# A transformer layer in fp32 split products: the attention loop turned into an unrolled pipeline over units of four heads

**Profile.** One profiled execution on the slowest core, in us unless ns is written; L12 is line 12 of the kernel. 1 busy time (PEld: TensorE's weight loads), 2 busy tenths in 40 slices (PEclk: granted clock), 3 DMA queues, 4 the chain that ended last, 5 costly groups with the idle time before them and its releaser, 6 DMA issues.

```text
span 792.6 us, 13381 instructions
## 1 busy us (share of the span) xinstructions
PE 734.8 (93%) x4112; PEld 627.2 (79%) x4112; DVE 629.0 (79%) x1706; ACT 423.0 (53%) x1087; POOL 291.2 (37%) x256
## 2 busy tenths in 40 slices
PE   7978999998999999998999899998999899969978
PEld 6867788887788788887788788887788788858756
DVE  6789987699777997699777997699768996696763
ACT  3566764385545764386445764376446763353320
POOL 6422652247201742246202741255202740322620
PEclk8999999999999999999999999999999999999989
DMA  6010101001100101011100101010100110020011
GB/s 236 28 41 14 55 28 40 14 15 67 40 0 13 53 26 40 13 38 42 40 13 0 53 26 40 13 53 26 40 13 0 40 41 1 1 81 26 1 41 67
DMA packets 15147, 28.08 MB, mean 35 GB/s; under 512 B 1808, under 2 KB 2064, under 8 KB 14992
## 3 DMA queue, kind: packets, MB, share of 16 engines
q1 hardware_dynamic: 15120, 27.75, 10.7%
HBM read 25.64 MB, written 2.10 MB: 35 GB/s over the span
## 4 chain that ended last, share of the span: by engine, by line
PE 37%; DVE 34%; ACT 14%; issue 12%; ACTq 1%; DMA 1%; DVEq 0%; SPq 0%; POOL 0%
PE ob L386 6%; PE ob L388 6%; PE ob L387 6%; DVE probs L1006 6%; ACT probs L699 5%; DVE rope_cos L1037 5%; DVE probs L982 4%; ACT rope_sin L693 4%; DVE shift L992 3%; DVE rope_sin L1026 3%; PE pj L386 3%; PE pj L387 2%; PE pj L388 2%; PE ob L446 2%; DVE oT_lo L1048 2%
## 5 line engine op out<-in xcount | busy, mean ns | idle before, releaser
L699 ACT ACTIVATE probs<-probs,shift 128x256 f32<-128x256 f32 (+1 forms) x256 | 120.9, 475 | 153.7 <-DVE shift L992 153.1
L882 POOL TENSOR_TENSOR wq_lo<-wq_raw,wq_hi 128x512 fp32r<-128x512 f32 x32 | 55.5, 1735 | 309.1 <-ACT wq_hi L693 309.1
L386 PE MATMUL pj<-xT_hi,wq_hi 128*128 128x512 f32 x256 | 105.5, 412 | 2.3 <-POOL wq_lo L882 2.3
L386 PE MATMUL ob<-wo_hi,oT_hi 128*128 128x512 f32 x240 | 95.8, 399 | 6.8 <-DVE oT_lo L1048 6.1
L388 PE MATMUL pj<-xT_hi,wq_lo 128*128 128x512 f32 x256 | 100.3, 392 | 0.0
L387 PE MATMUL pj<-xT_lo,wq_hi 128*128 128x512 f32 x256 | 100.0, 391 | 0.0
L388 PE MATMUL ob<-wo_hi,oT_lo 128*128 128x512 f32 x240 | 93.7, 390 | 0.0
L387 PE MATMUL ob<-wo_lo,oT_hi 128*128 128x512 f32 x240 | 93.5, 390 | 0.0
L693 ACT ACTIVATE rope_sin<-pj 64x512 f32<-64x512 f32 x128 | 75.9, 593 | 27.2 <-PE pj L388 25.3
L982 DVE CUSTOM_DVE_ANT_0 probs<-sc,band_sb 128x256 f32<-128x256 f32 (+1 forms) x256 | 89.2, 385 | 0.3 <-issue 0.3
L1063 DVE TENSOR_TENSOR resid<-ob,resid 128x512 f32<-128x512 f32 x60 | 41.2, 687 | 53.3 <-PE ob L388 52.7
(11 more groups left out here) (176 smaller groups left out, 1961.9 us busy)
## 6 DMA issues: line engine op xcount, KB each, us to landing
wq_raw<-in_wq SPq DMA_DIRECT2D x32, 256.0 KB, 2.6
wo_raw<-in_wo SPq DMA_DIRECT2D x32, 256.0 KB, 2.8
resid<-in_x SPq DMA_DIRECT2D x8, 256.0 KB, 5.1
wk_raw<-in_wk SPq DMA_DIRECT2D x8, 256.0 KB, 3.4
wv_raw<-in_wv SPq DMA_DIRECT2D x8, 256.0 KB, 2.9
layer_out<-k_rot SPq DMA_DIRECT2D x8, 256.0 KB, 2.0
probs<-in_w_base SPq DMA_DIRECT2D x1, 1024.0 KB, 4.9
ag_sb<-in_a_gate SPq DMA_DIRECT2D x1, 274.0 KB, 5.4
```

The source lines that it names most:

```text
L386: nc.tensor.matmul(bank_cols, lhs[0], rhs[0], start=start, stop=False)
L699: last = nc.scalar.activation(s, s, ACT.Exp, bias=shift[:, j % 2, b:b + 1], scale=SM_SCALE, accum_out=row_sum[:, j % 2, b:b + 1])
L882: nc.gpsimd.tensor_tensor(lo, raw, hi.bitcast(F32), ALU.subtract).then_inc(lo_ready, 1)
```

**Timings so far.**

| what | value |
|---|---|
| time, median of three runs | 796.75 us (796.75 to 798.64) |
| profiled execution, first to last instruction | 792.6 us |
| TensorE matmul busy, instructions | 734.8 us (93%), 4112 |
| VectorE busy, instructions | 629.0 us (79%), 1706 |
| ScalarE busy, instructions | 423.0 us (53%), 1087 |
| GpSimd busy, instructions | 291.2 us (37%), 256 |
| TensorE busy from 120 to 620 us | 479.4 of 500 us |
| TensorE busy from 720 to 760 us | 32.98 of 40 us |
| mean granted TensorE clock | 0.989 |

**Computes.**

```python
B, S, HIDDEN, HEADS, KV_HEADS, HEAD_DIM, WINDOW = 2, 512, 512, 32, 8, 128, 128
# attention on layernorm(x)
q, k, v = rope(x @ wq), rope(x @ wk), x @ wv        # 32, 8 and 8 heads of 128
scores = einsum('bqhgd,bshd->bhgqs', q, k) * HEAD_DIM ** -0.5
allowed = (j <= i) & (j > i - WINDOW)               # a band of 128 keys
attn = softmax(where(allowed, scores, neg))
x = x + einsum('bhgqs,bshd->bqhgd', attn, v).reshape(B, S, 4096) @ wo
# ffn on layernorm(x)
gate = softmax(xf @ W_gate.T); thr = sigmoid(xf @ W_thr + b_thr) * 0.125
w = relu-like selection of gate - thr, divided by its sum    # 8 experts
x = x + xf @ W_base.T + b_base + 2.0 * einsum('ner,ne,eor->no', xf @ A_w.T, w, B_w)
```

**Change tried.** The loop over groups becomes a straight program of 64 slots, each one head of one batch row, and five slots behind them. A unit is four heads of one batch row. In slot s TensorE projects the queries of s+1, transposes the probabilities of one query block (128 queries) of all four heads of the unit before, takes the scores of s, projects the output of the block of slot s-5 and multiplies P times V for the block of s-4 in 512 columns (four heads side by side). Values are projected with the activations as the stationary operand, two groups at once in 256 columns, so they come out with keys on partitions. Keys are multiplied by minus the softmax scale, so the row minimum goes straight to the exponential. Two of the four query blocks are normalised on ScalarE, two on GpSimd. One ring of four raw buffers serves all weights.

```diff
+UNITS = KV_HEADS * BATCH
+SLOTS = UNITS * PER_GROUP
+TAIL = 5
+RAW = 4
+RING = 6
...
+def side_projections(s):
+    u, j = unit_of(s), s % PER_GROUP
+    if j == 1 and u + 1 < UNITS:
+        return [("k", u + 1)]
+    if j in (0, 2) and group_of(u) % 2 == 0:
+        return [("v", (u, j // 2))]
+    return []
...
+            def load_weight(at):
+                kind, n, _ = WEIGHTS[at]
+                src = w_base[:, n * HIDDEN:(n + 1) * HIDDEN] if kind == "wb" else \
+                    {"wq": wq, "wk": wk, "wv": wv, "wo": wo}[kind][n]
+                wait(sp, w_lo_ready, at - RAW + 1)
+                sp.dma_start(raw[:, at % RAW, :], src).then_inc(w_in[at % RAW], 16)
...
-            def probs_v(g, j, t):
-                use = pv_use(g, j, t)
-                wait(pe, trans_taken, trans_use(g, j, t, 1) + 1)
-                wait(pe, o_taken, use - 1)
-                for i, (kb, slot) in enumerate(((0, 0), (2, 4), (1, 2))):
-                    v = slice((t * QB + kb) * P, (t * QB + kb + 1) * P)
-                    pc = slice(slot * P, (slot + 2) * P)
-                    q0 = min(kb, QB - 2) * P
-                    o = o_bank[t][:, q0:q0 + 2 * P]
-                    for n, (a, b) in enumerate(((v_hi, pT_hi), (v_hi, pT_lo), (v_lo, pT_hi))):
-                        nc.tensor.matmul(o, a[:, v], b[:, t, pc], start=(i == 0 and n == 0), stop=False,
-                                         skip_group_check=True)
-                mm = nc.tensor.matmul(o_bank[t][:, (QB - 1) * P:], v_last[:, t, :],
-                                      pT_last[:, t, :], start=False, stop=True, skip_group_check=True)
-                mm.then_inc(o_done, 1)
+            def probs_v(at):
+                w, i = divmod(at, QB)
+                t, g = batch_of(w), group_of(w)
+                mine = slice(g % 2 * D, (g % 2 + 1) * D)
+                wait(pe, oT_lo_ready, at)
+                pe.wait_ge(proj_taken, TURN["v", (g // 2 * 4 + t, i // 2)] + 1)
+                pe.wait_ge(low_taken, at + 1)
+                v = (v_hi[:, t, i, mine], v_lo[:, t, i, mine])
+                mm = three(pv_bank[:, :], v, (low_hi[:, :], low_lo[:, :]), True, i == 0)
+                if i:
+                    pe.wait_ge(up_taken, upper_before(at + 1))
+                    v = (v_hi[:, t, i - 1, mine], v_lo[:, t, i - 1, mine])
+                    mm = three(pv_bank[:, :], v, (up_hi[:, :], up_lo[:, :]), False, True)
+                mm.then_inc(pv_done, 1)
...
+            def project_values(u, part):
+                n = TURN["v", (u, part)]
+                pe.wait_ge(w_lo_ready, NTH["wv", group_of(u) + 1] + 1)
+                if u == 1:
+                    pe.wait_ge(xT_lo_ready, BLOCKS)
+                wait(pe, proj_taken, n - 1)
+                for a in range(2):
+                    b = batch_of(u) * QB + 2 * part + a
+                    for c in range(KT):
+                        mm = three(pj_bank[n % 2][:, a * 2 * D:(a + 1) * 2 * D],
+                                   (xT_hi[:, c, tok(b)], xT_lo[:, c, tok(b)]),
+                                   (wv_hi[:, :, tok(c)], wv_lo[:, :, tok(c)]), c == 0, c == KT - 1)
+                mm.then_inc(proj_done, 1)
...
+            def transpose_probs(at):
+                w, i = divmod(at, QB)
+                pe.wait_ge(probs_a_ready if i < 2 else probs_b_ready, (w + 1) * PER_GROUP)
+                wait(pe, low_taken, at)
+                for h in range(PER_GROUP):
+                    own = slice(0, P) if i == 0 else slice(P, 2 * P)
+                    mm = nc.tensor.transpose(tl_bank[:, tok(h)], probs[:, w % 2, i, h, own], eye_sb[:, :])
+                mm.then_inc(low_done, 1)
+                if i == 0:
+                    return
+                wait(pe, up_taken, upper_before(at))
+                for h in range(PER_GROUP):
+                    mm = nc.tensor.transpose(tu_bank[:, tok(h)], probs[:, w % 2, i, h, 0:P], eye_sb[:, :])
+                mm.then_inc(up_done, 1)
...
+            def out_projection(at):
+                w, i = divmod(at, QB)
+                g = group_of(w)
+                pe.wait_ge(oT_lo_ready, at + 1)
+                wait(pe, resid_added, at)
+                for h in range(PER_GROUP):
+                    n = g * PER_GROUP + h
+                    if batch_of(w) == 0 and i == 0:
+                        pe.wait_ge(w_lo_ready, NTH["wo", n] + 1)
+                    mm = three(ob_bank[:, :], (oT_hi[:, at % 2, tok(h)], oT_lo[:, at % 2, tok(h)]),
+                               (wo_hi[:, n % RING, :], wo_lo[:, n % RING, :]), h == 0, h == PER_GROUP - 1)
+                mm.then_inc(out_done, 1)
...
+            for s in range(SLOTS + TAIL):
+                if s + 1 < SLOTS:
+                    project_heads("q", s + 1)
+                if 4 <= s < SLOTS + 4:
+                    transpose_probs(s - 4)
+                if s < SLOTS:
+                    scores(s)
+                if s >= 5:
+                    out_projection(s - 5)
+                if 4 <= s < SLOTS + 4:
+                    probs_v(s - 4)
+                if s < SLOTS:
+                    for kind, number in side_projections(s):
+                        if kind == "k":
+                            project_heads("k", number)
+                        else:
+                            project_values(*number)
+                if SLOTS <= s < SLOTS + 4:
+                    down_and_gate(s - SLOTS)
+                if SLOTS - 2 <= s < SLOTS + 4:
+                    transpose_y(s - SLOTS + 2)
...
+            def k_swap(u):
+                src = pj_bank[TURN["k", u] % 2]
+                act.wait_ge(proj_done, TURN["k", u] + 1)
+                wait(act, k_added, u)
+                nc.scalar.activation(k_sin[0:half, :], src[half:D, :], ACT.Copy, scale=-SM_SCALE)
+                nc.scalar.activation(k_sin[half:D, :], src[0:half, :], ACT.Copy, scale=-SM_SCALE)\
+                    .then_inc(k_swapped, 1)
...
+            def normalise(s):
+                u, j = unit_of(s), s % PER_GROUP
+                act.wait_ge(inv_ready, s + 1)
+                for i in range(2):
+                    e = probs[:, u % 2, i, j, 0:P if i == 0 else 2 * P]
+                    last = nc.scalar.activation(e, e, ACT.Copy, scale=inv_sum[:, s % SMALL, i:i + 1])
+                last.then_inc(probs_a_ready, 1)
...
+            def pT_split(at):
+                act.wait_ge(low_done, at + 1)
+                wait(act, pv_done, at)
+                copy(low_hi[:, :], tl_bank[:, :]).then_inc(low_hi_ready, 1)
+                if at % QB:
+                    act.wait_ge(up_done, upper_before(at + 1))
+                    copy(up_hi[:, :], tu_bank[:, :]).then_inc(up_hi_ready, 1)
...
+            for s in range(SLOTS + TAIL):
+                if s >= 5:
+                    o_split(s - 5)
+                if 0 < s <= SLOTS:
+                    for kind, number in side_projections(s - 1):
+                        if kind == "k":
+                            k_swap(number)
+                        else:
+                            v_split(*number)
+                    normalise(s - 1)
+                if SLOTS - 1 <= s:
+                    y_split(s - SLOTS + 1)
+                if s + 1 < SLOTS:
+                    swap(s + 1)
+                for at, _, _ in weights_at(s):
+                    weight_split(at)
+                if 4 <= s < SLOTS + 4:
+                    pT_split(s - 4)
+                if s < SLOTS:
+                    exp_pair(s, 0)
+                    exp_pair(s, 1)
+                if s + 1 < SLOTS:
+                    q_split(s + 1)
+                if 0 < s < SLOTS:
+                    for kind, number in side_projections(s - 1):
+                        if kind == "k":
+                            k_split(number)
...
+            def normalise(s):
+                u, j = unit_of(s), s % PER_GROUP
+                pool.wait_ge(inv_ready, s + 1)
+                e = probs[:, u % 2, 2:4, j, :]
+                inv = inv_sum[:, s % SMALL, 2:4].unsqueeze(2).to_broadcast([P, 2, 2 * P])
+                nc.gpsimd.tensor_tensor(e, e, inv, ALU.mult).then_inc(probs_b_ready, 1)
...
+            def mask_pair(s, p):
+                u, j = unit_of(s), s % PER_GROUP
+                dve.wait_ge(scores_done, 2 * s + p + 1)
+                for i in (2 * p, 2 * p + 1):
+                    w = P if i == 0 else 2 * P
+                    c0 = (i % 2) * 2 * P
+                    last = nc.vector.tensor_tensor_reduce(
+                        out=probs[:, u % 2, i, j, 0:w], in0=sc_bank[p][:, c0:c0 + w], in1=band_sb[:, 2 * P - w:2 * P],
+                        scale=1.0, scalar=HIGHEST, op0=ALU.add, op1=ALU.min, accum_out=row_min[:, s % SMALL, i:i + 1])
+                last.then_inc(scores_masked, 1)
...
+            def inverse(s):
+                dve.wait_ge(exp_done, 2 * s + 2)
+                nc.vector.reciprocal(inv_sum[:, s % SMALL, :], row_sum[:, s % SMALL, :]).then_inc(inv_ready, 1)
...
```

**Predicted.** The prediction took TensorE, by its issue time plus waits, to bound the kernel. From 797 us it took 15 us of issue and 30 us of waiting, filling and draining included, giving about 752 us, range 728 to 785 us.

**Effect.** The edit saved 6.7% of the run time.

The changed kernel takes 743.86 us (median of four runs, 743.02 to 744.07), 0.9334 of the time before (95% interval 0.9321 to 0.9347): 53 us less. The profiled execution spans 742.3 us.

The account below looks back on a forecast made before the run.

Parts of the forecast that it names:

- TensorE bounds the kernel, so that a shorter program shortens the time: Whole kernel: TensorE, busy 734.8 of 792.6 us and working in order, sets the time by issue time plus waits.
- VectorE is no rival, as it loses work: VectorE in the changed kernel: loses the normalising, shifts and value copies, so doesn't bound it; no separate chance given.
- Waits: 30 us expected to go: TensorE's 58 us of idle time: about 30 us goes, with four slots between scores and P times V.
- Filling and draining: Both ends of the deeper pipeline: gives some time back, already counted inside the 30 us.
- The reason given for the bank waits, a spot that the new order doesn't have: Key and value projections: 17.5 us waiting for VectorE to free a projection bank, in a spot the new order lacks.
- Issue time: 15 us forecast: TensorE's program: 15 us of issue goes, from P times V, values without transposes and fewer precision changes together.
- The values: Value projections: 64 transposes, 6 us, go; 2 us is given back as the projection runs in 256 columns.
- The 11 us for fewer steps from full-precision to split matmuls: Full-precision work ahead of ordinary matmuls: 64 places instead of 32 x 6, 128 x 0.09 = 11 us less.
- the last block's own product: Full-precision part of P times V before: counted as 4 x 0.14 us per unit of four heads.
- P times V in 512 columns instead of 256 is worth little: P times V per unit of four heads: 4.9 us becomes 4.8 us, nearly no gain by itself.
- ScalarE at 490 us: ScalarE: 128 normalising passes add 60 us to 423 us, roughly 490 us, 7.7 us of a 10 us slot, below TensorE.
- The slot of 11 us that would have made the kernel slower: In-order ScalarE queue holds up transposes or next query: slot 11 us, not 10; about 815 us; chance of slower 0.10.

**Why the prediction was right, and which steps of it were not.**

The main cause of the 53 us is that TensorE stopped waiting. A group of four heads and both batch rows takes 88.35 us before and 81.63 us after, 8 x 6.72 = 54 us. Of the 6.72 us, 3.7 us are waits that the trace lists, nearly all for VectorE, 1.4 us are short ones that it doesn't, 1.3 us are a shorter TensorE program, and 0.3 us stays unassigned. Before, the chain that ended last ran 37% through TensorE, 34% through VectorE and 14% through ScalarE; after, 86% through TensorE.

- **The total**, 752 us forecast, is 8 us above the measured 743.9 us, inside the range of 728 to 785 us.
- **TensorE bounds the kernel, so that a shorter program shortens the time: this step failed for the kernel before.** The prediction took busy 93% for the bound. With the last block's full-precision product left out, the kernel before lost 1.8 us of TensorE work a group and got only 0.41 us shorter, 791.4 us in all, while the listed waits grew from 3.95 to 4.85 us. A chain that passed between VectorE, ScalarE and TensorE set the period with it. In the changed kernel the step holds: P times V made 0.47 us longer a group lengthened the group by 0.65 us.
- **VectorE is no rival, as it loses work: true after.** In the changed kernel, 128 normalising passes put back on VectorE made a group only 0.54 us longer (751.9 us in all), since VectorE idles 2 us a slot there. In the old order VectorE's work did count: with the normalising of one batch row moved from VectorE to ScalarE, and nothing else, the kernel before took 780.5 us, 16 us less. How much of the whole gain the lighter VectorE makes is not shown by this.
- **Waits: 30 us expected to go, about 41 us went in the groups** (8 x 5.1). The listed ones fell from 54.5 to 26.4 us over the whole span, as forecast; the term was too small by the short waits that no list names, 8 x 1.4 = 11 us. Filling and draining gave back 1 to 4 us: 54 us in the steady stretch, 50.3 us between the two spans, 52.9 us between the two times.
- **The reason given for the bank waits, a spot that the new order doesn't have, was not it by itself.** The two waits per group were those of the value projections alone, not of the keys as well. With both value projections put behind each other in the changed kernel, a group took 81.60 us and no such wait returned. In the kernel before, holding GpSimd's key rotation until VectorE had normalised cut four passes from 3.79 to 1.07 us, yet removed one of the two waits and brought 5 us (792.0 us): the other wait grew, as the chain behind it stayed.
- **Issue time: 15 us forecast, about 10 us measured, and that close partly by luck.** The values came out as forecast: the 64 transposes took 0.79 us a group, 6 us, and their projection in 256 columns gives back 2 us (48 steps take 5.74 us a group; the 24 steps of 512 columns before cost 24 x 0.227 = 5.45 us where none follows a wait). The 11 us for fewer steps from full-precision to split matmuls don't exist as a cost of the step: with twice as many of them the changed kernel's group took 81.62 us. What went in their place is the last block's own product, which the prediction priced at 0.14 us a pair: 64 pairs at 0.14 us and 0.09 us behind each, 15 us, of which the 512 columns give back 8 us (72 x 0.119 us a group became 9.54 us).
- **P times V in 512 columns instead of 256 is worth little: right.** Split into 256 columns again it takes 10.01 us a group instead of 9.54 us, 4 us in all; that kernel took 751.0 us.
- **ScalarE at 490 us: right**, 478.3 us. The slot of 11 us that would have made the kernel slower did not come: a slot takes 81.63 / 8 = 10.2 us, and ScalarE is busy 64% of the span.
- **The straight program** in place of the loop was not in the prediction; with the loop of the kernel before written out alone it took 794.8 us, 2 us less.

What stays open: moving the normalising and leaving the last product out together brought the old order to 775.8 us, with a chain of 37% TensorE, 28% ScalarE and 24% VectorE. The 32 us from there to 743.9 us are put down to the new order as a whole, above all to the four slots between scores and P times V; that is argued, as no run changed that distance alone. Nor did a run change alone the other work that VectorE loses: the value copies, and the 128 small passes that made the exponentials' shift (52.1 us busy before), which stood directly ahead of ScalarE's exponentials.

**What to carry to other kernels.**

A TensorE that is 93% busy may still not be what sets the time: look at whether the chain that ended last runs through it, and try whether taking work from it shortens the period or only lengthens its waits. Where the chain goes round several engines within one step, relieving one engine moves the wait to the next; an order with more steps between the producer and the consumer had none of these waits here, and there a change of TensorE's program showed in full in the time. Which part of the new order did it has to be varied alone to be known. Price small parts by the distance between starts over a whole period, not by the one matmul that takes longer.

**What the runs showed of the hardware.**

- VectorE's normalising passes (tensor_scalar, SBUF to SBUF) took 3.79 us for four while GpSimd rotated keys, and 1.07 us when GpSimd was held until they were done. The Trainium skill, "SBUF — State Buffer", section "Who interferes with whom", says that VectorE and GpSimd share a pair of ports under an exclusive lock, that tensor_scalar is among the VectorE operations that can take it, and that whoever comes second is then blocked fully; the two durations agree with it.
- The small passes are hit as well: a tensor_scalar on 128x2 elements took 0.17 us with GpSimd idle and 1.14 us beside GpSimd in the kernel before, directly ahead of ScalarE's exponentials; the mean of all 128 is 0.41 us.

```profile
263.05 1.14 DVE L992 TENSOR_SCALAR shift<-row_max 128x2 f32<-128x2 f32 x1
...
271.66 0.17 DVE L992 TENSOR_SCALAR shift<-row_max 128x2 f32<-128x2 f32 x1
```

- The first split matmul behind full-precision ones holds its follower for 0.20 us instead of 0.12 us, but four full-precision transposes take 0.35 us with a split matmul behind them and 0.44 us with full-precision work behind; the sum over a slot doesn't change.
- While the deeper pipeline fills, TensorE waits once for 3.5 us, up to 59.1 us, and from 60.0 to 66.6 us the granted clock is 0.50, the lower level of 1.2 GHz; from 40 to 120 us it is 0.96 in the kernel after, 1.00 before (behind the busy times of the five engines stands the clock, then the DMA share and GB/s):

```profile
40.00:120.00 80.00, 75.08 (x416) 65.37 (x415) 53.47 (x141) 58.16 (x149) 34.07 (x29) 0.96 0.14 41
```
